# Attention heads in strips of 32 rows, the softmax shift as a bias of the exponential, and two attentions run as one sequence

## The edit

- A head takes 32 contraction rows, and four heads stand in the four 32-row strips; the 33rd row, its memsets and its DMAs are gone. The query and key parts are written to scratch twice, once for each position in which the product needs them, and read back by one DMA of 128 partitions per block in place of four or eight smaller ones.
- The shift is one number per two heads (one for the first query block, one for the rest), from the largest query and key norms, and is given to the exponential as its bias. Whether every row is safe with it is worked out on the side, and a branch into a general path (row maxima, one head and one query tile at a time) is tested once per query block.
- The second attention has its own value tile. The two attentions are one list of runs: the first query block of the second attention takes groups 0 and 1 with the first twelve key tiles, then these groups with the last four tiles, then groups 2 and 3. The preparation of the last block stands beside these steps, and the two partial sums are kept in a tile and added.
- The lower bound of the second attention's rows uses 32 keys instead of 64, with one matmul per tile of rows instead of two.
- Small constants are loaded after the first attention's transfers instead of before them.

```diff
-        KA = sb("key_rows", [P, PAIRS * S], F32R)
-        QA = sb("query_rows", [P, 2 * PAIRS * BLK], F32R)
+        KA = sb("key_rows", [P, G * S], F32R)
+        QA = sb("query_rows", [P, 2 * G * BLK], F32R)
...
+            spans = [(g, 0, T) for g in range(G)]
+            if a == 2 and qb == 0:
+                spans = [(0, 0, OLD), (1, 0, OLD), (0, OLD, T), (1, OLD, T), (2, 0, T), (3, 0, T)]
...
+            def keys_out(a, b):
+
+                sp.wait_ge(A[a]["k_split"], b + 1)
+                for i in range(NP):
+                    sp.dma_start(k_scratch[a - 1, i, :, :, :, b * BLK:(b + 1) * BLK].rearrange("j d h t -> (d h) j t"),
+                                 k3[:, b]).then_inc(k_out[b], 16)
...
+            def rows_in(dst, scratch, a, g0, g1, t0, t1):
+
+                src = scratch[a - 1].rearrange("i j d (g f) t -> f (i j d) g t", f=HG)
+                return sp.dma_start(dst, src[:, :, g0:g1, t0:t1])
...
+            keys_out(1, 0)
+            queries_out(1, 0)
+            first_key_rows(0)
+            query_rows(1, 0)
+            keys_out(1, 1)
+            queries_out(1, 1)
+            first_key_rows(1)
+            query_rows(1, 1)
+            keys_out(1, 2)
+            first_key_rows(2)
+            keys_out(1, 3)
+            first_key_rows(3)
+            queries_out(1, 2)
+            queries_out(1, 3)
+
+            for t, s in ((wo, wo_d), (wqkv, wqkv_d), (wproj, wproj_d), (gw, gw_d), (iota, iota_d), (gb, gb_d)):
                 sp.dma_start(t[:, :], s).then_inc(ld_e, 16)
...
-            def shift_row(a, b):
-                sp.wait_ge(A[a]["final"], b + 1)
-                for half in range(2):
-                    r = half * HALF + ROWS
-                    sp.dma_start(qaf[r:r + 1, b % 2, :, :], negf[half::2, :]).then_inc(A[a]["c_row"], 16)
...
+            for g, r in enumerate(runs_in(1, NB - 1)):
+                sp.wait_ge(S_set, 2 * (r["t0"] + S // P))
+                rows_in(kaf[:, g:g + 1, 0:OLD * P], k_scratch, 2, g, g + 1, 0, OLD * P).then_inc(k_early[g], 16)
+            query_rows(2, 1)
+            keys_out(2, NB - 1)
+            sp.wait_ge(k_out[NB - 1], 64)
+            rows_in(kaf[:, :, OLD * P:S], k_scratch, 2, 0, G, OLD * P, S).then_inc(k_late, 16)
...
-                for hh in range(2):
-                    rows = slice(hh * HALF, hh * HALF + KR)
-                    pair = g * HG // 2 + p
-                    last = mm(score_banks(t, p)[:, hh, lo:BLK], KAv[rows, pair, kt_at:kt_at + P], QAv[rows, slot, pair, lo:BLK])
-                last.then_inc(s["S"], 1)
...
+                for p in range(2):
+                    if 2 * t + p:
+                        pe.wait_ge(exp, 2 * t + p)
+                    for hh in range(2):
+                        rows = slice((2 * p + hh) * ROWS, (2 * p + hh + 1) * ROWS)
+                        last = mm(score_banks(t, p)[:, hh, step["lo"]:BLK],
+                                  KAv[rows, r["g"], step["kt"] * P:(step["kt"] + 1) * P],
+                                  QAv[rows, r["qb"] % 2, r["g"], step["lo"]:BLK])
+                    last.then_inc(S_set, 1)
...
-                    nc.scalar.activation(Pr[:, i % 2, 2 * p:2 * p + 2, lo:BLK], score_banks(t, p)[:, :, lo:BLK],
-                                         ACT.Exp, scale=SCALE).then_inc(s["exp"], 1)
...
+                    nc.scalar.activation(Pr[:, t % 2, 2 * p:2 * p + 2, lo:BLK], score_banks(t, p)[:, :, lo:BLK],
+                                         ACT.Exp, bias=bias[:, shift, 2 * r["g"] + p:2 * r["g"] + p + 1], scale=SCALE).then_inc(exp, 1)
...
-            attention(1, side1, after1)
+            for name in ("k_taken", "q_taken", "v_taken", "nk_max", "nq_taken"):
+                pe.wait_ge(A[1][name], NB)
+            mine = None
+            for a in (1, 2):
+                for qb in range(NB):
+                    pe.wait_ge(q_rows[qb % 2], 16 * (2 * (a - 1) + qb // 2 + 1))
+                    side, freed = side_of(a, qb), freed_in(a, qb)
+                    for r in runs_in(a, qb):
+                        mine = run(r, side, freed, mine)
...
+                if r["opens"] and r["closes"]:
+                    ins = copy(accs[:, :], sums)
+                elif r["closes"]:
+                    ins = tt(accs[:, :], sums, half[:, r["g"], :], ALU.add)
+                else:
+                    ins = copy(half[:, r["g"], :], sums)
...
+            dve.wait_ge(ld_e, 16 * 10)
+            dve.wait_ge(init, 3)
+            for a in (1, 2):
+                for qb in range(NB):
+                    attention(a, qb)
```

More of the change, by code:

```diff
@@ L96, with general_tiles @@
 OPS = len(IN_SHADE)
[L99 to L105, removed]
+def general_tiles(a, qb):
+    banks = qb + 1 if a == 1 else NB
+    return banks, sum(b + 1 if a == 1 else NB for b in range(qb))
 def build(nc, xT_d, x_d, wa_d, wo_d, wqkv_d, wproj_d, ln1w_d, ln1b_d, ln2w_d, ln2b_d, gw_d, gb_d,
@@ L307, in _ @@
                 sp.dma_start(ln[:, n:n + 1], s).then_inc(ld_e, 16)
+            sp.dma_start(kc[:, :], kc_d).then_inc(ld_k, 16)
             sp.dma_start(xn[:, :, :], x_d.rearrange("(t p) d -> p t d", p=P)).then_inc(ld_x, 16)
[L310 to L317, removed]
-                for half in range(2):
-                    for i in range(NP):
-                        r = half * HALF + i * NP * DK
-                        sp.dma_start(kaf[r:r + NP * DK, pairs, t0:t1], src[half, :, pairs, t0:t1]).then_inc(done, 16)
@@ L323, in query_rows @@
[L323 to L329, removed]
+            sp.dma_start(cmask, cmask_d).then_inc(ld_c, 16)
@@ L396, in _ @@
-            sp.wait_ge(A[2]["q_split"], NB)
-            to_scratch(2, q3, q_scratch, last)
-            sp.wait_ge(A[2]["parts_out"][1], 64)
+                else:
+                    query_rows(2, 0)
+                keys_out(2, qb - 1)
+                queries_out(2, qb - 1)
+            for b in range(NB - 1):
+                sp.wait_ge(k_out[b], 64)
+            sp.wait_ge(gen_passed, NB)
+            for g, r in enumerate(runs_in(1, NB - 1)):
+                sp.wait_ge(S_set, 2 * (r["t0"] + S // P))
+                rows_in(kaf[:, g:g + 1, 0:OLD * P], k_scratch, 2, g, g + 1, 0, OLD * P).then_inc(k_early[g], 16)
@@ L400, in sorted_rows @@
+            for e in range(E):
+                sp.dma_start(W2v[:, e], w2_d[e].rearrange("(c p) n -> p c n", p=P)).then_inc(ld_m, 16)
             def sorted_rows(b):
@@ L449, in project1 @@
                 src = xT[:, b * BLK:(b + 1) * BLK]
-                for n in range(4):
+                for n in (2, 3, 0, 1):
                     name = "q" if n < 2 else "k"
@@ new lines, in lows, with bounds, count_ok @@
+                pe.wait_ge(low_taken, b * LOWS + i)
+                mm(ps7, sq[:, 2, i * P:(i + 1) * P], kblk[:, :]).then_inc(low_mm, 1)
+            def bounds(n, sets, *after):
+                turn_taken()
+                for a in after:
+                    pe.wait_ge(*a)
+                pe.wait_ge(diag_set, n)
+                mm(ps[:, 7, 0:sets * H], onesf[0:H, :], kdg[:, 0:sets * H]).then_inc(bound_mm, 1)
+            def count_ok(a, *after):
+                turn_taken()
+                pe.wait_ge(*after)
+                pe.wait_ge(ok_set, a)
+                mm(ps[0:1, 7, 0:1], oks[:, 1:2], onesf[:, 0:1]).then_inc(ok_mm, 1)
@@ new lines, in keys_there, with general @@
+            def keys_there(r):
+                if r["a"] == 1:
+                    pe.wait_ge(k_rows[r["qb"]], 16)
+                elif r["qb"] == 0:
+                    if r["opens"]:
+                        pe.wait_ge(k_early[r["g"]], 16)
+                    if r["closes"]:
+                        pe.wait_ge(k_late, 16)
+            bad = {}
+            def general(a, qb, steps):
+                s = A[a]
+                banks, older = general_tiles(a, qb)
+                vals = values_of[a]
+                units = HG * G * TB
+                if qb == 0:
+                    pe.wait_ge(flag, a)
+                    bad[a] = pe.value_load(flags[0:1, a - 1:a], min_val=0, max_val=P)
+                with pe.If(bad[a] != 0):
+                    pe.wait_ge(exp, 2 * steps + 2)
+                    with pe.Fori(0, G) as g:
+                        with pe.Fori(0, TB) as i:
+                            pe.wait_ge(s["gen_staged"], g * TB + i + (qb * G * TB + 1))
+                            for hh in range(HG):
+                                pe.wait_ge(s["gen_unit"], g * (TB * HG) + i * HG + (hh + qb * (units + 1) + 1))
+                                for c in range(banks):
+                                    last = mm(ps[:, c, :], QS[:, hh * P:(hh + 1) * P], KA[:, bass.ds(g * S + c * BLK, BLK)])
+                                last.then_inc(s["gen_scored"], 1)
+                                for c in range(banks):
+                                    seen = (g * (TB * HG) + i * HG) * banks + (hh * banks + older * units + c + 1)
+                                    pe.wait_ge(s["gen_exp"], seen)
```

(180 more changed lines are left out.)

905 lines of the change are left out of this document (321 added, 584 removed), and 7 rows, old and new, of tables (PREP_AT, SIDE1_AT).

## The program it belongs to

```python
scores = jnp.einsum('bhqd,bhkd->bhqk', Q, K) / jnp.sqrt(jnp.float32(D_K))   # D_K = 8, 16 heads, S = 2048
scores = jnp.where(causal, scores, -jnp.inf)                                # first attention only
attn = jax.nn.softmax(scores, axis=-1)
out = jnp.einsum('bhqk,bhkd->bhqd', attn, V)
...
x = _layernorm(x + out @ o_proj_weight.T)
...
x = x + _msa(_layernorm(x, ln1_w, ln1_b), w_qkv, w_proj)                    # second attention
x = x + _moe_mlp(_layernorm(x, ln2_w, ln2_b), gate_w, gate_b, w1, w2)       # argmax over 8 experts
x = _layernorm(x0 + x)                                                      # x0: the input of this layer
```

## Baseline

| what | value |
|---|---|
| median of 3 runs | 1054.31 us (1051.79 to 1065.52) |
| the profiled execution's own time | 1064.28 us |
| its span | 1062.5 us |
| TensorE matmul busy | 897.7 us (84%) |
| TensorE weight load busy (overlaps matmul) | 396.7 us (37%) |
| ScalarE busy | 799.4 us (75%) |
| VectorE busy | 363.0 us (34%) |
| GpSimd busy | 231.3 us (22%) |
| exponentials | 832, 745.1 us busy, median 1024 ns |
| TensorE clock granted, mean | 0.904 of full speed |
| DMA moved | 43.03 MB, mean 41 GB/s |

### One profiled run, no edit

The page is one execution under the profiler, slowest core; times in us unless marked ns, Lnnn a source line. Parts: engine busy times, 40 slices in busy tenths (PEclk is TensorE's granted clock), DMA queues, the critical chain, the costliest instruction groups (busy, mean ns, idle before and its releaser), DMA issues.

```text
span 1062.5 us, 24426 instructions
## 1 busy us (share of the span) xinstructions
PE 897.7 (84%) x9822; PEld 396.7 (37%) x9822; DVE 363.0 (34%) x1022; ACT 799.4 (75%) x908; POOL 231.3 (22%) x361
## 2 busy tenths in 40 slices
PE   4594999999998963999998999998999989994261
PEld 2241444344443432343334444443444434442031
DVE  6550442431332134220004233244332433324552
ACT  7173778789988941999998988988889889981230
POOL 6341111112001111000002133123233132331243
PEclk9786899899999985899999999999999999997565
DMA  7796013010017124900020000211000010000101
GB/s 246 152 129 116 3 41 42 1 42 2 2 48 93 31 31 86 176 25 2 2 41 14 14 2 2 45 28 31 2 2 17 12 36 2 1 12 16 35 1 35
DMA packets 30258, 43.03 MB, mean 41 GB/s; under 512 B 3904, under 2 KB 14656, under 8 KB 30144
## 3 DMA queue, kind: packets, MB, share of 16 engines
q1 hardware_dynamic: 28576, 37.75, 18.1%
q0 software_dynamic: 1536, 3.67, 1.2%
q10 hardware_dynamic: 32, 0.03, 0.0%
HBM read 28.73 MB, written 12.45 MB: 39 GB/s over the span
## 4 chain that ended last, share of the span: by engine, by line
PE 70%; DVE 9%; DMA 7%; ACT 7%; issue 3%; SPq 2%; POOL 1%; another core or an unknown queue 1%; POOLq 0%; ACTq 0%; DVEq 0%
PE ps L437 65%; DMA k_scratch<-parts 4%; ACT probs L862 4%; PE ps L442 3%; PE ps L694 2%; DMA query_rows<-neg_shift_final 1%; ACT key_rows L899 1%; SPq L329 1%; ACT squares_blockdiag L876 1%; SPq L321 1%; DVE ln_stats L1079 1%; DVE ln_newton L1072 1%; DVE squares_blockdiag L1371 1%; DVE ln_newton L1074 1%
## 5 line engine op out<-in xcount | busy, mean ns | idle before, releaser
L862 ACT ACTIVATE probs<-ps 128x1024 f32<-128x1024 f32 (+3 forms) x832 | 745.1, 1004 | 129.2 <-PE ps L437 126.1
L437 PE MATMUL ps<-probs,values 128*9 128x256 f32 (+1 forms) x6528 | 439.0, 382 | 2.0 <-DVE q_rotated L1227 1.7
L437 PE MATMUL ps<-query_rows,key_rows 33*128 33x512 f32 (+3 forms) x1664 | 333.2, 462 | 39.8 <-DMA query_rows<-neg_shift_final 19.2
L437 PEld LDWEIGHTS ps<-probs,values 128*9 128x9 f32 x6528 | 145.1, 91 | 218.5 <-issue 116.7
L437 PEld LDWEIGHTS ps<-query_rows,key_rows 33*128 33x128 f32 x1664 | 141.1, 190 | 228.8 <-ACT probs L862 125.0
L972 POOL TENSOR_SCALAR_AFFINE_SELECT probs<-probs 128x256 f32<-128x256 f32 x128 | 53.2, 416 | 275.9 <-ACT probs L862 273.8
L1005 POOL COPY expert_stage<-early_late 128x512 f32 x72 | 45.3, 667 | 163.7 <-PE ps L437 163.7
L1227 DVE COPY q_rotated<-ps 128x512 f32<-128x512 f32 x32 | 22.1, 690 | 164.4 <-PE ps L437 147.6
L986 POOL DMA_INDIRECT z_sorted<-z_rows,row_shift x16 | 15.8, 990 | 229.5 <-issue 168.1
L1001 POOL COPY expert_stage<-parts 128x512 f32 x72 | 47.9, 708 | 54.8 <-PE ps L437 49.3
L937 ACT ACTIVATE expert_stage<-parts 128x512 f32 x24 | 15.1, 630 | 50.0 <-DVE row_shift L1366 27.6
(11 more groups left out here) (168 smaller groups left out, 627.0 us busy)
## 6 DMA issues: line engine op xcount, KB each, us to landing
query_rows<-q_scratch SPq DMA_DIRECT2D x64, 128.0 KB
key_rows<-k_scratch SPq DMA_DIRECT2D x20, 256.0 KB, 8.2
q_scratch<-parts SPq DMA_DIRECT2D x8, 512.0 KB, 3.5
k_scratch<-parts SPq DMA_DIRECT2D x8, 512.0 KB, 3.7
key_rows<-k_scratch SPq DMA_DIRECT2D x16, 192.0 KB, 6.6
parts<-in_w SPq DMA_DIRECT2D x1, 2048.0 KB, 17.3
early_late<-in_w SPq DMA_DIRECT2D x8, 256.0 KB, 6.2
early_late<-z_sorted SPq DMA_DIRECT2D x4, 384.0 KB, 3.1
```

The lines of the kernel that those rows point to most:

```text
L437: return nc.tensor.matmul(out, l, r, start=start, stop=stop, skip_group_check=True)
L862: nc.scalar.activation(Pr[:, i % 2, 2 * p:2 * p + 2, lo:BLK], score_banks(t, p)[:, :, lo:BLK], ACT.Exp, scale=SCALE).then_inc(s["exp"], 1)
```

## Timing with the edit

Change in run time: +8.2%.

The changed kernel takes 1141.9 us (median of 10 runs, 1134.25 to 1293.92). The kernel before takes 1055.64 us in 10 runs beside it. The ratio is 1.0816, with a 95% interval of 1.0783 to 1.0848: slower by 8%. One run of each kernel lies far outside (1293.92 us at a granted clock of 0.548, and 2619.81 us of the kernel before), and the ratio is taken over the fast runs alone.

The account below looks back on a forecast made before the run. Bounds: ScalarE in clean steps, TensorE in steps with side work and in the first attention, a serial chain between the attentions, transfers at the start. Sum: 1054 - 33 (gap) - 25 - 14 (strips) - 7 (start) = 975 us, range 930 to 1018.

Parts of the forecast that it names:

- the term of the strips: Score matmul pairs overlap where TensorE is behind: 25 us off the last three query blocks, 14 off the first attention.
- The start: Kernel start: shift row's 11.97 us vanish, against scratch rows written twice and small constants queued behind; minus 7 us together.
- the shift row: Kernel start: a transfer the start waits 11.97 us for, which was to vanish.
- The doubled scratch writing: Kernel start: rows written to scratch twice; in the slower case this and the late constants hold the start by 40 us.
- The closed gap: Between the attentions: 39.3 us of missing exponentials filled with older keys, some 6 us given back; minus 33 us.
- The strongest case against: Scratch traffic and late constants cost 40 us, pairs don't overlap, moved preparation costs 25 us: about 1085 us.

## Afterwards

### Why the prediction was wrong

The forecast was 975 us, faster by 7.5%; the kernel takes 1141.9 us, 8.2% longer than before. The main cause is two costs that the sum left out or made far too small: the load order at the start, 77.0 us (1141.9 us as changed, 1064.95 us with nothing but the late loads moved), and the bias operand of the exponential, 40.3 us (1064.95 us with it, 1024.66 us without, which leaves the softmax shift out). Without both the same change is some 3% faster than the kernel before (1024.66 against 1062.54 us), so even then it wins 38 us where 79 were forecast; what is missing is the term of the strips. Times of different groups of runs stand beside 1055.64 to 1062.54 us of the kernel before, so the 77 us are good to some 7 us; the 40.3 us are from one group.

**The start: forecast minus 7 us, measured plus 66.** Up to the end of the second query block the changed kernel takes 234.8 us, the kernel before 168.6. This is the step that failed most, in its sign. The forecast said that the constants "now queue behind these transfers" and netted that against the 12 us of the shift row, a transfer that the change drops. It priced the transfers and not who waits for them. VectorE waits for all ten constants before it does anything in the attention, and TensorE needs VectorE's bound for a matmul in the second step, so the whole kernel stops until the last of them, of 0.5 KB, lands: 85.8 us without an exponential, with the DMA engines busy a quarter to a third of the time up to 120 us. The 1 MB load of the input rows, which the change moved behind the constants, then costs 33 us more: with the constants alone moved the kernel still took 1097.91 us, and it took moving that load too to come to 1064.95 us. With both moved the same stretch takes 155.2 us, 13.4 us less than before: the shift row's wait is won, as forecast. The doubled scratch writing, which was forecast as a danger, shows no net cost then. It does make the queue longer (the first attention's transfers are issued until 127.2 us, in the kernel before until 93.3 us); how much of the 77 us the late loads owe to that was not tested.

**The bias operand: not in the sum.** The forecast took the exponential's length as given, although the diff gives it a new operand and the profile shows ScalarE setting the pace. With a tile of zeros as bias in the otherwise unchanged kernel before, the 128x1024 exponential grew from 1054 to 1146 ns and the kernel took 1094.01 us instead of 1060.98. Taking the operand out of the changed kernel gave back 91 ns (1140 to 1049) and 41 us. All 832 exponentials are 67.9 us longer together; the rest of that is hidden where ScalarE waits for others anyway: from the second query block to the last exponential it waits 102.9 us without the operand and 74.7 us with it. The Trainium skill, page ScalarE: Activation LUTs, section What ACT_TABLE_LOAD costs, states about 93 ns for each pointer operand of an ACTIVATE; the traces agree, with 82 to 106 ns by form between the kernel before and the changed one.

**The closed gap: forecast minus 33 us, measured minus 30.** The forecast filled the 39.3 us without an exponential between the attentions and gave back 6 us for the preparation that moves into the next steps. Beside the kernel before, the one with the loads moved and without bias spends 42.4 us less on the first attention's last block and what follows (159.9 to 117.5) and 12.3 us more on the next block (121.6 to 133.9), where the preparation now stands. The mechanism was right. That the net size is so close is in part luck: the preparation cost twice what was forecast, and the 42.4 us also hold whatever else that block won. All this is read from the traces; the gap alone was not put back.

**The strips: forecast minus 39 us, measured near nothing.** The term was mis-sized. The forecast took 25 of at most 40 us of ScalarE's waiting in the last three query blocks and 14 of at most 32 us in the first attention, at a price of 0.46 us per pair of score matmuls, read out of a step in which four last 0.92 us. But ScalarE sets the pace of that step, and the 0.92 us hold a wait for a free slot. Where TensorE is behind and the four go out together they took 0.73 us in two halves already, and 0.51 us in strips: 0.22 us to win per step. The kernel before at such places:

```profile
754.63 0.73 PE L437 MATMUL ps<-query_rows,key_rows 33*128 33x512 f32 x4
...
756.32 1.94 ACT L862 ACTIVATE probs<-ps 128x1024 f32<-128x1024 f32 x2 [1.24 <-PE ps L437]
...
766.66 1.94 ACT L862 ACTIVATE probs<-ps 128x1024 f32<-128x1024 f32 x2 [0.56 <-PE ps L437]
```

In strips, with the constants moved and no bias operand, the wait of 0.56 us is 0.33 us (at 753.53 us of that trace), so the 0.22 us arrive. The wait of 1.24 us stays 1.24 us: there TensorE's value matmuls first wait for VectorE's copy of a group's sums (0.28 us before, 0.53 us in strips), and faster scores gain nothing. With the loads moved and no bias operand, the last three query blocks take 136.8 + 147.5 + 138.1 = 422.4 us against 414.8 before. In them one long wait of ScalarE per block grew, from 2.2 us each to 3.7, 8.3 and 3.6 us (6.5 to 15.6 us together), and two waits of 2.5 us are new; all its other waits fell from 39.3 to 33.2 us. So the strips win some 6 us there, and longer stops take that and more. The second and third blocks of the first attention win 9.5 us; strips and the halved lower-bound matmuls were not told apart there.

The long waits stand where TensorE passes the branch into the general path, in the last group of each block. TensorE stops there for 2.54, for 2.96 and 2.40, and for 2.48 us, and in each of these four stops the trace has a 16 KB load of instructions (DMA queue 8) that starts within 0.5 us of the stop's start. In the kernel before TensorE stops 0.78 us near the same steps, and no such load starts in the stop. That TensorE waits for its instructions there is read from this coincidence and was not tested.

The strongest case against, 1085 us, named the late constants and gave them, with the scratch traffic, 40 us. It had the right place at the start and half its size there, and no word on the exponential.

### What to carry to other kernels

When a load moves down a queue, ask which is the first instruction that waits for it, and what that engine owes to the others: half a KB that lands late stops a kernel for as long as all the megabytes ahead of it take. An operand that looks free is paid once per instruction, so multiply it by the count on the engine that sets the pace before trading it for a little less work elsewhere. And a duration read in a paced step is the pace, not the price; take the price from a place where the engine is behind.

### What the runs showed of the hardware

- A bias of one value per partition lengthens an ACTIVATE by nearly the same time whatever its size: between the traces before and after 1054 to 1140 ns at 128x1024, 866 to 948 at 128x768, 632 to 738 at 128x512, 384 to 488 at 128x256.
- Four 32-row score matmuls that go out together take 0.51 us, as long as two alone (0.50 us). The Trainium skill, page TensorE: Matmul & The Clock Gate, section Measured speedup vs the span model, gives a speedup of 3.07 for four such strips; here only two strips against four could be read, and that pair of numbers agrees with strips that run side by side.
- In the changed kernel the issue of one 512 KB write to scratch held SyncE's queue for 17.27 us while the DMA engines were busy 0.26 of the time at 72 GB/s (60 to 80 us). In the kernel before they were busy 0.92 of the time in the same window, at 122 GB/s. What held that issue was not tried.
